# One instruction stream per engine for a two-layer attention and mixture-of-experts kernel, with the opening of layer two written into the close of layer one

## The chip, the cores and the metric

The kernel runs on one core of one Trainium2 chip. The metric is the device time of one execution in microseconds (us); lower is better. Besides the timed runs there is one profiled execution, from which all rows below come. In its views PE is TensorE (PEld its weight loads), DVE is VectorE, ACT is ScalarE, POOL is GpSimd and SP is SyncE; L12 is line 12 of the kernel.

## The reference, cut to what matters

x has 16 batches of 256 tokens with 128 features. Each of two layers computes s and g from the layer-normed x and adds their product to x:

```
x  = x + attn0(layernorm(x)) * silu(moe0(layernorm(x)))     # layer one
x  = x + mem1(layernorm(x))  * silu(moe1(layernorm(x)))     # layer two
```

attn0 is softmax attention with 16 heads of 8. moe0 is two stages, each the sum of the top 2 of 8 experts (128 to 128) without gate weights. mem1 projects x to keys, values and queries, runs a two-matrix memory network (8 to 32 to 8 per head) forward on the keys, takes the gradient of its loss, clips it, makes new matrices from it, and runs the network on the queries. moe1 is two shared and 16 routed experts of width 64, top 4, with softmax gates.

## The kernel before, in words

A batch is one unit of work, 256 tokens as two tiles of 128 partitions. All of x stays on the chip (x_all). Each engine has its own in-order instruction queue, and all ordering between engines is by semaphores: a Signal counts how often a step was done, and now(i) is the count that says that it was done for batch i. Within a layer the steps of several batches are interleaved by hand: each engine runs a function turn(i) for a range of i, which calls the steps of batch i, i+1, i+2 and so on, in a written order. In layer one i runs over TURNS, from -4 to 18; in layer two over TURNS1, from -7 to 20. So the first and last turns of a layer are partly empty: in each the pipeline fills or drains.

The program has three blocks (nc.Block), and between two blocks all engines meet at a barrier.

- Block 1 (L268 to L334) is setup. SP issues x in four quarters, the attention weights behind the first, then the 16 layer-one experts (L277) and the layer-two experts (L278). ACT issues the constants and vectors, those that only layer two needs among them (L293, L294). PE waits for constants, attention weights and experts (L300 to L302). DVE clears some tiles, takes the row statistics of the first quarter (rows, L263), scales the projection weights (L330), and turns the statistics into scale and shift (layer_stats, L230: 18 dependent small instructions with the Newton roots of newton, L189; 21 for layer two).
- Block 2 (L451 to L1006) is layer one. DVE clears mneg (L871), on which ACT waits (L683). ACT normalises (L693), PE transposes (L465) and projects (L481, L493, L503), DVE picks the two experts (pick, L875), SP sends the expert masks through DRAM and back, spread over all partitions (L808, L811), POOL multiplies them into the tokens (L841), PE runs the experts (L597). Attention is in 8 pieces per batch: scores for the maximum (L519), maximum on DVE (L915), scores again transposed (L530), exponential on ACT (L734), product with the values (L561). The statistics of quarters two to four stand in DVE's first turns, their layer_stats after the third (L1005), which is between route (the pick) of batch 1 and the first maximum. Before the last turn but one, DVE runs layer_stats for layer two's first 12 batches and scales its projection weights (second_weights, L336).
- Block 3 (L1126 to L2001) is layer two. DVE sets ms (L1733) and runs layer_stats for the last 4 batches (L1737). ACT normalises (L1503), PE transposes (L1226) and projects (L1265), DVE takes the inverse roots of all norms of several batches in one chain (roots, L1794), multiplies them into keys and queries (L1818); PE transposes these (L1326), ACT copies them (L1551), and PE and ACT run the memory and the experts (up, L1301), whose outputs DVE multiplies with the gates that PE spreads (L1314, L1927). POOL computes the weighted projections, the slope of the activation (slopes, L1192) and the final update (L1198); SP fills default tiles and stores the output.

In blocks 2 and 3 each engine first gives every one of its signals a start count (11 to 25 semaphore increments per engine). The PSUM banks: in layer one, banks 0 to 3 hold the score pieces, 4 and 5 the attention output, 6 and 7 everything small; layer two uses all eight with another division.

## Time and profile before

| what | us |
|---|---|
| median of 3 runs | 916.48 |
| the 3 runs | 909.08, 916.48, 919.28 |
| the profiled execution, its time | 916.66 |
| its span, first to last instruction | 914.9 |
| PE busy, of the span | 789.3 (86%) |
| DVE busy | 654.0 (71%) |
| ACT busy | 553.7 (61%) |
| POOL busy | 267.3 (29%) |
| mean granted TensorE clock | 0.955 of full |

The profiled execution has 1.8 us outside its span (916.66 against 914.9) and lies 0.2 us from the median. Busy time of PE includes waiting inside its pipeline, so a busy PE isn't PE at its peak. Shares over the span are means over stages with different limits; the windows below part them.

### The profile page before, as it was taken

How to read it: one execution, taken by the hardware profiler on the slowest of the kernel's cores; microseconds unless marked ns; L12 is line 12 of the kernel's file. 1: busy time of each engine (PE TensorE's matmuls, PEld its weight loads, DVE VectorE, ACT ScalarE, POOL GpSimd, SP SyncE). 2: the span in 40 equal slices, each digit the busy share in tenths (PEclk: the TensorE clock that was granted, in tenths of full speed). 3: DMA queues.
4: the chain of work that ended last, by engine and by line, in shares of the span. 5: the costliest groups of instructions: out<-in, count | busy, mean ns of one | idle time of the engine just before them, and what ended most of it. 6: DMA issues, size and time to landing. Idle time of an engine off the chain costs nothing. (4 is left out here: it accounts for less than half of the span.)

```text
span 914.9 us, 17183 instructions
## 1 busy us (share of the span) xinstructions
PE 789.3 (86%) x5808; PEld 557.9 (61%) x5808; DVE 654.0 (71%) x1804; ACT 553.7 (61%) x899; POOL 267.3 (29%) x249
## 2 busy tenths in 40 slices
PE   0578999999999999999873799999999999999884
PEld 0346777777777777776641466666666666666653
DVE  4545767666666767666526568888888888888776
ACT  1214555555555555554532778888888888888751
POOL 1114334433444334433410122222222222222110
PEclk9878999999999999999985789999999999999987
DMA  8122122212222122212101000000000000000000
GB/s 285 46 93 70 72 93 93 80 63 93 95 93 76 66 93 94 74 68 93 47 1 44 0 1 10 22 21 21 21 19 11 20 21 16 21 21 22 21 13 18
DMA packets 19334, 48.77 MB, mean 53 GB/s; under 512 B 1712, under 2 KB 14512, under 8 KB 14896
## 3 DMA queue, kind: packets, MB, share of 16 engines
q1 hardware_dynamic: 18672, 45.82, 13.9%
q10 hardware_dynamic: 576, 1.85, 0.6%
q8 instruction: 48, 0.79, 0.4%
q14 instruction: 38, 0.31, 0.1%
HBM read 40.06 MB, written 2.36 MB: 46 GB/s over the span
## 5 line engine op out<-in xcount | busy, mean ns | idle before, releaser
L915 DVE TENSOR_REDUCE mneg<-psum 128x4 fp32r<-128x1024 f32 x128 | 156.8, 1225 | 57.3 <-PE psum L519 56.3
L734 ACT ACTIVATE pT<-psum 128x1024 f32<-128x1024 f32 x128 | 131.1, 1024 | 76.2 <-PE psum L530 75.2
L841 POOL TENSOR_TENSOR xm<-masks,xnT 128x512 f32<-128x512 f32 x64 | 81.4, 1273 | 203.2 <-PE psum L597 173.1
L597 PE MATMUL psum<-xm,wT 128*128 128x256 f32 x512 | 135.3, 399 | 0.0
L841 POOL TENSOR_TENSOR xm<-masks,yT 128x512 f32<-128x512 f32 x64 | 81.3, 1273 | 88.0 <-PE psum L597 85.4
L597 PEld LDWEIGHTS psum<-xm,wT 128*128 128x128 f32 x512 | 93.7, 195 | 17.2 <-issue 0.4
L519 PE MATMUL psum<-kst,qst 32*128 32x256 f32 x512 | 66.0, 333 | 15.3 <-DVE mneg L915 11.6
L1301 PE MATMUL psum<-xnTs,wT 128*128 128x256 f32 x288 | 76.4, 396 | 0.1
L1442 PE MATMUL psum<-actT,wT 128*128 128x256 f32 x288 | 74.4, 391 | 0.0
L519 PEld LDWEIGHTS psum<-kst,qst 32*128 32x128 f32 x512 | 40.5, 188 | 55.2 <-issue 48.4
L1192 POOL TENSOR_TENSOR slope<-slope,bell 128x512 f32<-128x512 f32 x32 | 39.9, 1268 | 106.3 <-DVE bell L1829 106.3
L530 PE MATMUL psum<-qst,kst 32*128 32x256 f32 x512 | 65.2, 328 | 2.8 <-ACT pT L734 2.8
L561 PE MATMUL psum<-pT,v 128*32 128x256 f32 x1024 | 65.8, 384 | 0.3
L1442 PEld LDWEIGHTS psum<-actT,wT 128*128 128x128 f32 x288 | 52.6, 194 | 9.9 <-issue 4.8
L1301 PEld LDWEIGHTS psum<-xnTs,wT 128*128 128x128 f32 x288 | 51.7, 197 | 11.2 <-ACT actT L1612 5.1
L1612 ACT ACTIVATE actT<-psum 128x512 f32<-128x512 f32 (+1 forms) x80 | 43.5, 548 | 10.2 <-PE psum L1301 9.4
L905 DVE SCALAR_TENSOR_TENSOR kst<-psum,cst,khi 128x1024 fp32r<-128x1024 f32 x16 | 20.5, 1284 | 37.7 <-ACT khi L724 37.7
L530 PEld LDWEIGHTS psum<-qst,kst 32*128 32x128 f32 x512 | 41.1, 186 | 6.4 <-issue 4.9
L1198 POOL TENSOR_TENSOR x_all<-x_all,y 128x256 f32<-128x256 f32 x16 | 11.6, 727 | 109.7 <-DVE y L1972 109.7
L1927 DVE TENSOR_TENSOR actT<-psum,actT 128x512 f32<-128x512 f32 x64 | 41.0, 681 | 2.6 <-PE psum L1314 2.6
L1837 DVE TENSOR_TENSOR hh<-h,kmv 128x256 f32<-128x256 f32 x16 | 20.1, 1256 | 29.6 <-ACT hh L1603 29.6
L905 DVE SCALAR_TENSOR_TENSOR qst<-psum,cst,qhi 128x1024 fp32r<-128x1024 f32 x16 | 20.5, 1284 | 28.2 <-ACT qhi L722 28.2
(219 smaller groups left out, 1675.2 us busy)
## 6 DMA issues: line engine op xcount, KB each, us to landing
masks<-mask_rows SPq DMA_DIRECT2D x32, 1024.0 KB, 4.7
nwf<-vec SPq DMA_DIRECT2D x16, 192.0 KB, 2.2
x_all<-in_L_attn_x SPq DMA_DIRECT2D x4, 512.0 KB, 11.4
hz<-zeros SPq DMA_DIRECT2D x16, 128.0 KB, 2.0
out<-x_all SPq DMA_DIRECT2D x16, 128.0 KB, 1.8
wT<-weights SPq DMA_DIRECT2D x1, 1152.0 KB, 9.2
wT<-weights SPq DMA_DIRECT2D x1, 1088.0 KB, 9.9
cst<-consts ACTq DMA_DIRECT2D x1, 834.5 KB, 9.1
```

The source lines that it names most:

```text
L519: ins = nc.tensor.matmul(scr[:, 0, g2, t * S:t * S + S], qst[r:r + 32, a % NQ, j, t * P:t * P + P], kst[r:r + 32, a % NQ, j, :], start=Tru ...
L530: ins = nc.tensor.matmul(scr[:, 1, g2, t * S:t * S + S], kst[r:r + 32, e % NQ, j, t * P:t * P + P], qst[r:r + 32, e % NQ, j, :], start=Tru ...
L561: last = nc.tensor.matmul(oT[32 * g:32 * g + 32, j, :], v1[:, e % NV, H * c + NG * j + g, :], pT[:, (NU * e + 2 * j + 1 - g // 2) % NPT, g ...
L597: last = nc.tensor.matmul(pb[:, 0:S], wT[:, T_EXP + E0 * l + 2 * c + e2, :], xm[:, l, c % 2, e2, :], start=False, stop=(c == NCH - 1 and e ...
L734: nc.scalar.activation(pT[:, (NU * e + u) % NPT, :, :, :].rearrange("p g c n -> p g (c n)"), scr[:, 1, :, :], ACT.Exp).then_inc(probs_read ...
L841: pool.tensor_tensor(xm[:, l, c % 2, :, :], masks[:, l, q, 2 * c:2 * c + 2, :], src.unsqueeze(1).to_broadcast([P, 2, S]), ALU.mult).then_i ...
L905: dve.scalar_tensor_tensor(out=st[:, b % NQ, :, :], in0=src, scalar=cst[:, sel:sel + 1], in1=hi[:, :, :].bitcast(F32), op0=ALU.mult, op1=A ...
L915: dve.tensor_reduce(o, scr[:, 0, :, :].rearrange("p g (t n) -> p g t n", t=TT), AX_X, ALU.max, negate=True).then_inc(max_taken.sem, 1)
L1301: last = nc.tensor.matmul(ph[:, m % 2, c % 2 * S:c % 2 * S + S], wT[:, T_UP + c, :], xnTs[:, k % NXT, :], start=True, stop=True)
L1442: last = nc.tensor.matmul(pf[:, 0:S], wT[:, T_DOWN + c, :], actT[:, g % 2, c, :], start=(c == 0), stop=(c == NC1 - 1))
L1612: nc.scalar.activation(actT[:, k % 2, 2 * m:2 * m + w, :].rearrange("p c n -> p (c n)"), ph[:, m % 2, 0:w * S], ACT.Gelu).then_inc(up_read ...
L1927: dve.tensor_tensor(a, ph[:, c % 2, :], a, ALU.mult).then_inc(gated.sem, 1)
```

## The change

The three blocks become one, so that no barrier stands between setup, layer one and layer two. Each engine gives all signals of both layers their start counts at the beginning. In place of the barriers there are waits for single things: for the first batches' scale and shift (first_normed), the scaled projection weights (setup_made), the experts, and so on.

Setup: DVE now takes statistics and layer_stats of the first quarter ahead of scaling the weights, and does the other three quarters' statistics in between; their layer_stats now follows route of batch 0. The three loads that only layer two needs go to SP's queue, behind a wait for the last quarter of x.

Layer one's turns 15 to 18 and layer two's turns up to -2 (-3 on PE and POOL) are no longer turns: their steps are written out by hand in one list per engine, interleaved. DVE runs layer_stats of layer two's first 12 batches right after turn 14, and that of the last 4 batches after layer two's turn 2. Layer two's PSUM banks are renumbered (pt, pq, pg, pf, ph; px stays) and tiles are allocated in another order, so that what layer two opens with doesn't lie where layer one still works. Functions with one name in both layers got a 2 in layer two. What the steps compute, and the turns that remain, are unchanged but for waits for layer one's last use of a place.

```diff
@@ SP, ACT, PE: setup
+                sp.wait_ge(x_in[XQ - 1], 16)
+                sp.dma_start(wT[:, T_UP:N_T, :], weights[:, T_UP:N_T, :]).then_inc(late_in, 16)
+                sp.dma_start(vec[:, V_LATE:N_V], vectors[:, V_LATE:N_V]).then_inc(late_in, 16)
+                sp.dma_start(cst[:, C_LATE:N_C], consts[:, C_LATE:N_C]).then_inc(late_in, 16)
...
-                act.dma_start(vec[:, V_LATE:N_V], vectors[:, V_LATE:N_V]).then_inc(late_in, 16)
-                act.dma_start(cst[:, C_LATE:N_C], consts[:, C_LATE:N_C]).then_inc(late_in, 16)
...
-                act.wait_ge(dve_turn0, 1)
+                act.wait_ge(first_normed, 1)
...
-                pe.wait_ge(weights_in, 16)
-                pe.wait_ge(experts_in, 16)
@@ PE: project_v, project_q, experts
+                    if b == 0:
+                        pe.wait_ge(weights_in, 16)
...
+                    if b == 0:
+                        pe.wait_ge(setup_made, 1)
...
+                        if n == 0 and l == 0:
+                            pe.wait_ge(experts_in, 16)
+                            pe.wait_ge(setup_made, 2)
@@ DVE: setup
+                dve.tensor_scalar(mneg[:, :, :, :].rearrange("p t j c -> p (t j) c"), ident.unsqueeze(1).to_broadcast([P, TT * NJ, P]), 0.0, None, ALU.mult
+                                  ).then_inc(ch.sem, ch.one())
+                rows(dve, 0)
+                dve.wait_ge(stats_ready, NT // XQ)
+                layer_stats(dve, ch, False, 0, B // XQ)
+                dve.sem_inc(first_normed, 1)
...
+                dve.sem_inc(setup_made, 1)
+                rows(dve, 1)
...
+                rows(dve, 2)
@@ PSUM banks of layer two
-        pt, pq, pg, pf = psum[:, 0, :], psum[:, 1, :], psum[:, 6, :], psum[:, 7, :]
+        pt, pq, pg, pf = psum[:, 6, :], psum[:, 7, :], psum[:, 4, :], psum[:, 5, :]
...
-        ph = psum[:, 4:6, :]
+        ph = psum[:, 0:2, :]
@@ POOL: after turn 14 (z is B - 1, the last batch)
+                update(z - 2)
+                for c in range(NCH):
+                    choose_tokens(z, 1, c)
+                weigh_projections(0)
+                update(z - 1)
+                pool.wait_ge(gT_ready.sem, gT_ready.now(z))
+                targets(0)
+                update(z)
+                pool.wait_ge(stats_ready, 2 * NT)
+                pool.memset(zeros[:, :, :], 0.0).then_inc(zeros_set, 1)
+                for i in TURNS1[5:]:
+                    turn2(i)
@@ PE: after turn 14
+                weigh(z - 1, 0)
...
+                both_scores(B, z, 4, False, False)
+                turn_attention(z - 1)
+                experts(z, 1, 0)
+                turn_tokens2(0)
+                experts(z, 1, 1)
+                unify(z - 1)
+                both_scores(B, z, 5, False, False)
+                project(0)
+                experts(z, 1, 2)
+                turn_tokens2(1)
+                experts(z, 1, 3)
+                weigh(z, 0)
+                both_scores(B, z, 6, False, False)
+                weigh(z, 1)
+                both_scores(B, z, 7, False, False)
+                project(1)
+                weigh(z, 2)
+                weigh(z, 3)
+                turn_kq(0)
+                hidden_keys(0)
+                turn_output(z)
+                first_output(0)
+                up(0, 0)
+                turn_attention(z)
+                turn_first(0)
+                up(0, 1)
+                up(0, 2)
+                unify(z)
+                turn_gates(0)
+                up(0, 3)
+                up(0, 4)
+                for i in TURNS1[5:]:
+                    turn2(i)
@@ ACT: after turn 14
+                probs(z, 2)
+                normalise2(0)
+                probs(z, 3)
+                attention_copy(z - 1)
+                normalise2(1)
+                probs(z, 4)
+                tokens_copy2(0)
+                probs(z, 5)
+                scale_projections(0)
+                projection_squares(0)
+                gate_tanh(z)
+                probs(z, 6)
+                gate_inputs(0)
+                tokens_copy2(1)
+                probs(z, 7)
+                scale_projections(1)
+                projection_squares(1)
+                output_copy(z)
+                router_exp(0)
+                kqT_copy(0)
+                keys_gelu(0)
+                attention_copy(z)
+                first_copy(0)
...
+                for i in TURNS1[6:]:
+                    turn2(i)
@@ DVE: turns of layer one, and after turn 14
+                for i in TURNS[:-4]:
                     turn(i)
+                    if i == TURNS[1]:
+                        rows(dve, 3)
+                        dve.wait_ge(stats_ready, NT)
+                        layer_stats(dve, late, False, B // XQ, B)
+                        dve.sem_inc(rest_normed, 1)
+                dve.wait_ge(stats_ready, NT + BE * TT)
+                layer_stats(dve, late, True, 0, BE)
+                dve.sem_inc(early_normed, 1)
+                attention(z - 1)
+                place_maxima(z, 1)
...
+                read_projections(0)
+                sum_squares(0)
+                gate(z)
+                roots(0)
+                keys_queries(0)
+                pick2(0)
+                read_projections(1)
...
+                first_sums(0)
+                statistics(z - 2)
+                gate_hidden(0, 0)
+                statistics(z - 1)
+                statistics(z)
+                for i in TURNS1[6:]:
+                    turn2(i)
+                    if i == TURNS1[9]:
+                        dve.wait_ge(stats_ready, 2 * NT)
+                        layer_stats(dve, late, True, BE, B)
+                        dve.sem_inc(late_normed, 1)
```

## Rows read from the trace of the kernel before

**Rows 1.** Windows: busy time and (instructions) by engine, granted clock, DMA share, GB/s
```profile
0.00:22.51 22.51, 0.00 (x0) 0.00 (x1) 9.44 (x52) 2.36 (x4) 4.06 (x8) 1.00 0.87 289
43.81:67.35 23.54, 16.78 (x66) 11.62 (x66) 11.24 (x19) 4.30 (x8) 3.76 (x3) 0.70 0.24 90
93.53:119.17 25.64, 25.27 (x218) 18.70 (x220) 17.50 (x38) 14.22 (x20) 9.97 (x8) 1.00 0.22 84
447.40:473.16 25.76, 21.99 (x214) 13.78 (x213) 6.42 (x12) 11.81 (x14) 6.37 (x6) 0.87 0.10 42
473.16:491.38 18.22, 3.13 (x20) 2.10 (x19) 11.03 (x52) 3.44 (x7) 1.04 (x2) 0.71 0.03 12
491.38:515.62 24.24, 17.42 (x52) 9.49 (x53) 11.93 (x53) 12.42 (x27) 3.44 (x4) 0.65 0.09 33
612.80:636.70 23.90, 22.05 (x149) 15.22 (x148) 20.70 (x64) 20.02 (x37) 5.81 (x7) 1.00 0.06 20
```

**Rows 2.** Timeline of the start: start, duration, engine, line, out<-in [idle before, releaser]
```profile
5.70 1.65 DVE L266 BATCH_NORM_STATS2 stats<-x_all 128x6 f32<-128x128 f32 x8
...
9.04 0.15 DVE L235 TENSOR_TENSOR nt<-stats 128x8 f32<-128x8 f32 x1
...
20.85 0.69 DVE L871 TENSOR_SCALAR mneg<-cst 128x1024 fp32r<-128x1024 f32 x1 [8.39 <-issue]
...
21.58 0.88 ACT L693 ACTIVATE xn<-x_all,shift,nrm 128x128 f32<-128x128 f32 x2 [17.43 <-DVE mneg L871]
...
25.75 0.17 DVE L877 TENSOR_TENSOR work<-psum,vec 128x16 f32<-128x16 f32 x1 [2.52 <-PE psum L481]
```

**Rows 3.** Timeline up to the first maximum of layer one
```profile
33.73 1.28 DVE L905 SCALAR_TENSOR_TENSOR qst<-psum,cst,qhi 128x1024 fp32r<-128x1024 f32 x1 [3.28 <-ACT qhi L722]
...
34.71 2.50 POOL L841 TENSOR_TENSOR xm<-masks,xnT 128x512 f32<-128x512 f32 x2 [30.07 <-DMA masks<-mask_rows]
...
38.92 0.19 DVE L235 TENSOR_TENSOR nt<-stats 128x24 f32<-128x24 f32 x1
...
43.81 1.23 DVE L915 TENSOR_REDUCE mneg<-psum 128x4 fp32r<-128x1024 f32 x1 [0.22 <-DVE shift L259]
```

**Rows 4.** DMA issues of the whole run: count, KB each, median us to landing
```profile
masks<-mask_rows SPq DMA_DIRECT2D x32, 1024.0 KB, 4.7
...
wT<-weights SPq DMA_DIRECT2D x1, 1152.0 KB, 9.2
...
cst<-consts ACTq DMA_DIRECT2D x1, 834.5 KB, 9.1
vec<-vectors ACTq DMA_DIRECT2D x1, 705.0 KB, 7.2
```

**Rows 5.** Timeline from the end of layer one into layer two
```profile
470.91 2.25 PE L561 MATMUL psum<-pT,v 128*32 128x256 f32 x32
...
488.44 1.65 ACT L1503 ACTIVATE xn<-x_all,shift,nrm 128x128 f32<-128x128 f32 x4 [11.27 <-issue]
...
489.00 0.17 DVE L235 TENSOR_TENSOR nt<-stats 128x8 f32<-128x8 f32 x1
...
492.99 0.17 DVE L259 SCALAR_TENSOR_TENSOR shift<-mean,nrm 128x8 f32<-128x8 f32 x1
...
503.93 0.58 ACT L1551 ACTIVATE kqT<-psum 128x512 f32<-128x512 f32 x1
...
515.62 0.71 PE L1314 MATMUL psum<-maskT,sel 128*128 128x256 f32 x4 [0.56 <-ACT actT L1612]
...
519.07 0.28 DVE L1806 SCALAR_TENSOR_TENSOR xr<-ms,cst 128x129 f32<-128x129 f32 x1
```

**Rows 6.** Timeline: a projection of layer two at a higher clock
```profile
519.97 1.77 PE L1265 MATMUL psum<-w_pro,xnTs 128*128 128x448 f32 x4 [1.69 <-ACT xnTs L1511]
```

**Rows 7.** Timeline: one DVE instruction alone, and beside POOL's L1192
```profile
512.07 0.42 DVE L1837 TENSOR_TENSOR hh<-h,kmv 128x256 f32<-128x256 f32 x1 [6.50 <-ACT hh L1603]
...
626.60 1.41 DVE L1837 TENSOR_TENSOR hh<-h,kmv 128x256 f32<-128x256 f32 x1 [1.45 <-ACT hh L1603]
```

More of the change, by code:

```diff
@@ new lines, in turn_kq @@
+                def turn_kq(k):
+                    if not here(k):
+                        return
+                    if k == 0:
+                        pe.wait_ge(gT_ready.sem, gT_ready.now(B - 1))
+                    pe.wait_ge(kq_ready.sem, kq_ready.now(k))
+                    pe.wait_ge(*last_user((h2_ready, k - 3), (h1_ready, k - 1)))
+                    for m in range(2):
+                        for t in range(TT):
+                            last = nc.tensor.transpose(pq[:, m * S + t * P:m * S + t * P + P], kq[:, k % NKQ, t, m * D:m * D + D], ident)
+                    last.then_inc(kq_turned.sem, 1)
@@ new lines, in second_output @@
+                def second_output(n):
+                    if not here(n):
+                        return
+                    pe.wait_ge(nw1_ready.sem, nw1_ready.now(n))
+                    pe.wait_ge(qhid_read.sem, qhid_read.now(n))
+                    pe.wait_ge(*last_user((h1_ready, n + 2), (h2_ready, n - 1)))
+                    for c in range(NJ):
+                        last = nc.tensor.matmul(pq[BD * c:BD * c + BD, 0:S], nw1[:, BD * c:BD * c + BD], aTq[:, c, :],
+                                                start=True, stop=True)
+                    last.then_inc(h2T_made.sem, 1)
@@ new lines, in gradient_0 @@
+                def gradient_0(g):
+                    if not here(g):
+                        return
+                    pe.wait_ge(dh1_ready.sem, dh1_ready.now(g))
+                    for h in range(2):
+                        for t in range(TT):
+                            last = nc.tensor.matmul(pg[64 * h:64 * h + 64, G0:G0 + HW], kq[:, g % NKQ, t, 64 * h:64 * h + 64],
+                                                    dh1[:, h, t, :], start=(t == 0), stop=(t == TT - 1))
+                    last.then_inc(g0_made.sem, 1)
@@ L793, in turn, with normalise2 @@
                     probs(e, 6)
-                for i in TURNS:
-                    turn(i)
-            @block.sync
-            def _(sp):
-                written = Steps(rows_out)
-                def spread(n, l):
+                def normalise2(f):
+                    if not here(f):
+                        return
+                    act.wait_ge(*((early_normed, 1) if f < BE else (late_normed, 1)))
+                    act.wait_ge(xn1_turned.sem, xn1_turned.now(f - 2))
+                    for t in range(TT):
+                        m = f * TT + t
+                        nc.scalar.activation(xn2[:, f % 2, t, :], x_all[:, f, t, :], ACT.Identity, scale=nrm[:, 0, m:m + 1],
+                                             bias=shift[:, m:m + 1]).then_inc(xn1_ready.sem, 1)
@@ L813, in turn @@
[L813 to L826 removed]
+                    act.wait_ge(nw_turned.sem, nw_turned.now(n))
+                    act.wait_ge(h2T_made.sem, h2T_made.now(n - 1))
@@ L875, in pick @@
+                dve.wait_ge(table_loaded, 1)
+                dve.wait_ge(ch.sem, ch.value())
+                dve.sem_inc(setup_made, 1)
+                rows(dve, 2)
+                late, picks = Steps(dve_late), [Steps(dve_route[l]) for l in range(2)]
                 def pick(n, l, src, read):
```

1546 lines of the change are left out of this document (759 added, 787 removed).

## The prediction

> **What bounds the kernel now.** I read the granted clock first (0.955 over the span), then the busy time by window, because the mean over the span hides two holes. In the middle of layer one PE is busy for 25.3 of 25.6 us at full clock, and nothing off PE sets the end there; in the middle of layer two no engine is full, PE 22.1 and DVE 20.7 of 23.9 us [rows 1]. The change alters neither kind of turn. It alters the stretches around them: from 0 to 22.5 us PE does nothing; from 43.8 to 67.4 it is busy for 16.8 of 23.5 us at clock 0.70; from 473.2 to 491.4 it is busy for 3.1 of 18.2 us, and from 491.4 to 515.6 for 17.4 of 24.2 us at clock 0.65, so about half of that time at the lower of its two levels [rows 1]. Then I read the timeline through both holes.
>
> At the start DVE's first layer_stats begin at 9.04; DVE is idle for 8.39 us before the clearing of mneg at 20.85, with no releaser but "issue", which is the barrier (PE holds it until the experts have landed); ACT's first pass waits for that until 21.58 [rows 2]. Later the layer_stats of three quarters stand from 38.92 up to 0.22 us before the first maximum at 43.81 [rows 3].
>
> At the passage the last products of attention end at 473.16 (470.91 + 2.25), ACT is idle for 11.27 us before layer two's first pass at 488.44, and then a single batch goes through a chain of dependent steps, without other work beside it: ACT's copy of the transposed keys at 503.93, the first gate products at 515.62, the second batch's roots at 519.07 [rows 5].
>
> **The start, step by step.** DVE clears mneg (0.69) before the statistics, which therefore begin at 5.70 + 0.69 = 6.4 and end at 8.05. layer_stats took from 9.04 to 12.46 (20.85 less the idle 8.39), 3.4 us, so scale and shift are ready at 11.5, and ACT starts at 11.6 instead of 21.58: 10.0 us earlier [rows 2]. The path then goes over PE and ACT to the pick of batch 0, which DVE began at 25.75 [rows 2] and could begin at 15.8. But now DVE does, after 11.5, six weight scalings, two quarters' statistics (1.65 each by [rows 2]) and three small steps for the expert bias, about 5.2 us (I allow 1.9 for the nine small ones, 0.2 each by the small instructions of [rows 2]), so it comes to the pick at 16.8. The shift is 9.0 us from there on. Next, the last quarter's statistics and layer_stats take 1.65 + 4.7 us (38.92 to 43.59, [rows 3]) after the pick, that is from about 18.4 to 24.7; the first strips, at 33.73 before, are due at 24.7. They just fit, and the 4.9 us between 38.92 and 43.81 leave the path: the first maximum comes at 43.81 - 9.0 - 4.9 = 30.0. **Term one: -13.8 us.** Bounds: -9.0 if the layer_stats collide and nothing of their 4.9 us is won; -18 if, besides, the clock of 0.70 after 43.8 [rows 1], with PE then idle for a shorter time ahead of it, rises and gives back 4 us of the 16.8 us of products.
>
> A moved load can undo some of this. The three loads for layer two, 1152, 834.5 and 705 KB [rows 4], were partly on ACT's queue and now stand on SP's, ahead of the first mask transfers, and all wait for x. Before, 22.5 us carried 289 GB/s, 6.5 MB [rows 1]; I see no hole that the new wait would open, since the 1 MB of experts is still under way then, so the loads end at about 21 us. The first masks are written at about 19.5; with the 4.7 us of the second transfer [rows 4] they are spread by 26 to 27, and POOL's first multiplication, at 34.71 before [rows 3], is needed by 28.7, just before the first maximum ends that lets the second score piece start. That leaves 2 us, and the price is nothing up to there. At the other end, if the masks came no earlier than before, term one shrinks by 34.7 - 28.7 = 6 us.
>
> The Trainium skill speaks against this edit ("DMA: Bandwidth & Descriptors", section "Queues, rings and completion order"): descriptors of one queue are consumed in ring order on each engine, while two queues take turns. By it the masks queue behind all three loads instead of beside two of them. No run here shows two such transfers in one queue; by the rule alone the 6 us would be lost.
>
> **The passage, step by step.** What was after the barrier now lies in the 25.8 us of layer one's turn 15, where DVE is busy for 6.4 us and ACT for 11.8 [rows 1]. DVE's layer_stats for 12 batches (21 instructions; 18 took 4.7 us in [rows 3], so 5.4) start after turn 14's last maximum, some 5 us into that window, and end some 5 us later. attention of batch 14 is queued behind them and is late by under 1 us, which PE doesn't see, as its transposes come four score pieces later. The weight scalings follow in idle time too. The start counts of the signals move to the wait for the constants, which is idle anyway.
>
> PE is the engine of that stretch that has little room (22.0 of 25.8 us), and what is put on it counts: two projections at 1.77 us [rows 6] and two pairs of transposes, 0.5 each by the columns (256 against 896): 4.5 us, with 0.5 for waits between them, 5 us. So the last attention products end at 478.2 in the times of before. The rest of the chain to the keys (scaling, squares, inverse roots, weighting by POOL) runs meanwhile on DVE, ACT and POOL, and I find it done by 476.5, before PE comes to turn_kq. Then 0.5 for the transposes and 0.9 for the attention copy ahead of it on ACT (two passes of [rows 2]): the copy of the keys starts at 479.6 instead of 503.93, 24.3 us earlier. From it to the first gate product it was 11.7 us [rows 5]; in this stretch now also stand the transposes of attention's output and the last steps of batch 15 (16 products of 128 columns, 2 us by [rows 6]) and ACT's copy for them; against that PE's clock should not be at 0.65 any more. I take 12.7, so the gates come at 492.3, 23.3 us earlier; two of DVE's statistics come between, 0.6 us on the path. **Term two: -22.7 us** at the roots of 519.07. Bounds: -11.3, the bare idle time of ACT, if batch 0's chain isn't overlapped at all; -28, if the stretch from 473.16 to 515.62 shrinks to the 20.5 us that PE is busy in it [rows 1], less a third for the clock.
>
> **What is paid later.** The layer_stats of the last 4 batches took 4.2 us, from 489.00 to 493.16, beside the first projection, off the path [rows 5]. They now stand in DVE's queue between two turns of layer two. There DVE is idle only 2 to 3 of 23.9 us [rows 1], most of it in one wait of 1.45 us for ACT's squares (626.60 in [rows 7]), which itself follows from DVE's gradient earlier in the same turn; so a delay goes round, and the next steps queued behind (the gates of the next batch, which PE's down products need) are late by all of it. **Term three: +4.2 us**, between 2.7 (the 1.45 us wait absorbs its part) and 6.2.
>
> The upper end of that is a collision: one DVE instruction that takes 0.42 us alone took 1.41 beside POOL's slopes [rows 7], and two such are possible among 21. The Trainium skill explains it ("SBUF — State Buffer", the section on the shared port pair: GpSimd and a DVE instruction with two SBUF inputs exclude each other, and the later one blocks). The trace agrees, 1.41 against 0.42.
>
> **The sum.** 916.66 - 13.8 - 22.7 + 4.2 = 884.4 us for the profiled execution, which stands 0.2 us from the median: 884.4.
>
> **The rivals.**
>
> *Only the waits go.* If the opening of layer two collides with PE's queue (an in-order queue: a projection that waits for ACT holds up layer one's score pieces behind it) so that the chain of batch 0 isn't hidden, term two is -11.3: 916.66 - 13.8 - 11.3 + 4.2 = 895.8. For it: PE has under 4 us free there. Against it: DVE and ACT have 19 and 14 us free [rows 1].
>
> *The masks come late.* Term one is -7.8: 890.4. For it: the late loads are in their queue now. Against it: 2 us of room, and loads that by their bytes end at 21 us.
>
> *The clock pays as well.* With shorter holes PE stays at its higher level: term one -18, term two -26: 916.66 - 18 - 26 + 4.2 = 876.9. For it: clocks of 0.70, 0.71 and 0.65 stand only around the holes [rows 1].
>
> *Slower: POOL and DVE block each other in layer two.* Layer two's turns are entered with another offset between DVE and POOL. POOL is busy for 5.8 us a turn, of which DVE pays about 1.0 now [rows 7]; if all of it fell on DVE's chain, a turn would cost up to 4.8 us more, and 16 turns 77 us: 961. It decides from 32.3 / 16 = 2.0 us a turn. Against it: POOL's steps in a turn are released by DVE's own, so the offset should settle as before.
>
> *It doesn't do what it says:* a wait that was set for a place in memory or PSUM holds an engine as long as the barrier did. Then only the start's 13.8 us less 4.2 are won: 907.
>
> **Chances.** The forecast 0.62, only the waits 0.14, late masks 0.08, clock 0.09, no gain at the passage 0.03, slower 0.04. The likeliest case's own range is 879 to 891 (its terms' smaller uncertainties, about 6 us together). To hold 8 in 10, with the clock's case below and the first rival above, and 4 us for the spread of runs (909 to 919 before), I give 873 to 899. A measurement of this kernel can tell about 1% from no change, 9 us: faster than 907 is 0.92, within it 0.04, slower 0.04.
>
> **What would show it.** Right: the first normalising pass on ACT at about 11.6, the first maximum at 30, POOL's first multiplication by 29; no idle time over 5 us on PE around 465 (before's 478); the first gate products 37 us earlier than 515.62, at 478.5; one turn of layer two, the third, 4 us longer than its neighbours of 23.9. Wrong: a POOL start after 30 (the masks), PE gaps between the last score pieces (the collisions), or turns of layer two above 24.5 us. Turns of layer one should keep 25.6 us.

## The result, and the profile after

| | median us | lowest to highest | ratio to before, 95% interval |
|---|---|---|---|
| predicted | 884.4 | 873 to 899 | |
| measured | 881.85 | 881.21 to 883.16 | 0.9636 [0.9579, 0.9694] |
| the same kernel, second time | 883.62 | 883.4 to 885.26 | 0.9626 [0.961, 0.9642] |
| the same kernel, third time | 884.11 | 881.05 to 890.16 | 0.9635 [0.9604, 0.9666] |

The total came out as forecast, but it is a sum of errors that cancel, so the hit is in part luck. The profiled execution of after has a span of 879.7 us, 35.2 less than before, at a mean granted clock of 0.968 (0.955 before). Its windows below are cut at places that both traces have (the first, ninth and last maximum of layer one, the roots of layer two), so that each row has a partner before. Columns are as in [rows 1]: start and end, length, busy time and instructions of PE, PEld, DVE, ACT and POOL, granted clock, DMA share, GB/s. First after:

```profile
30.38:56.05 25.67, 17.73 (x86) 12.54 (x85) 15.38 (x33) 5.08 (x10) 5.02 (x4) 0.79 0.22 83
...
434.64:453.82 19.18, 15.70 (x117) 10.64 (x112) 11.34 (x41) 12.11 (x18) 6.32 (x6) 0.91 0.00 1
453.82:475.40 21.58, 17.91 (x140) 11.28 (x136) 15.38 (x58) 16.80 (x31) 3.52 (x6) 1.00 0.02 5
475.40:495.80 20.40, 15.72 (x109) 10.54 (x110) 16.40 (x51) 17.15 (x30) 4.89 (x6) 1.00 0.13 45
543.43:572.57 29.14, 23.08 (x145) 15.98 (x144) 24.22 (x85) 20.59 (x37) 5.53 (x6) 0.92 0.06 21
572.57:599.15 26.58, 25.12 (x153) 17.29 (x152) 20.21 (x63) 19.61 (x36) 6.06 (x7) 0.90 0.04 14
599.15:623.04 23.89, 22.05 (x149) 15.24 (x148) 20.69 (x64) 20.00 (x37) 5.81 (x6) 1.00 0.06 20
814.58:839.75 25.17, 22.36 (x142) 15.53 (x141) 17.74 (x52) 16.07 (x28) 4.57 (x5) 0.86 0.06 19
```

The partners in the trace of before (first turn; last maximum to roots 0, 1 and 2; the drain's first turn; the partner of the two long turns is a quiet turn as in [rows 1], 23.9 us):

```profile
43.81:72.27 28.46, 20.14 (x84) 14.27 (x85) 15.39 (x32) 5.09 (x10) 3.76 (x3) 0.68 0.20 75
...
451.02:498.25 47.23, 25.50 (x189) 15.74 (x183) 18.94 (x82) 16.74 (x25) 7.56 (x8) 0.78 0.06 22
498.25:519.07 20.82, 16.49 (x64) 9.81 (x64) 10.86 (x37) 12.75 (x24) 2.35 (x3) 0.68 0.00 1
519.07:542.00 22.93, 18.38 (x109) 12.01 (x110) 15.64 (x52) 17.57 (x30) 4.72 (x5) 0.85 0.00 1
...
852.93:876.13 23.20, 20.04 (x142) 14.28 (x141) 18.23 (x51) 15.95 (x28) 4.55 (x5) 1.00 0.06 20
```

A turn of layer two is counted here from one start of the root chain to the next, so turn -1 goes from roots 1 to roots 2 and turn 2 from roots 4 to roots 5. The reader is to see four things. The first turn took 25.67 instead of 28.46 us, with PE busy for less time at a higher clock (0.79, 0.68). From the last maximum to the roots of batch 2 it was 47.23 + 20.82 + 22.93 = 90.98 us, and is 19.18 + 21.58 + 20.40 = 61.16. Two turns of layer two, not one, are too long: 29.14 and 26.58. And the drain's first turn lost 1.97 us at clock 0.86.

| part | predicted us | profile after, us |
|---|---|---|
| start up to the first maximum (43.81, 30.38) | -13.8 | -13.4 |
| first turns of layer one (up to the last maximum) | 0 | -3.0 |
| passage, last maximum to roots 2 | -22.7 | -29.8 |
| late scale and shift, turns 2 and 3 | +4.2 | +8.0 |
| drain of layer two (to the last roots, 906.81 and 871.70) | 0 | +3.2 |
| sum | -32.3 | -35.0 |

The other 0.2 us of the 35.2 lie in the turns between and in the end.

The start and the passage, in the timeline after (to be held against [rows 2, 3, 5]):

```profile
12.13 0.88 ACT L1256 ACTIVATE xn<-x_all,shift,nrm 128x128 f32<-128x128 f32 x2 [7.86 <-DVEq L1658]
...
27.08 2.48 POOL L579 TENSOR_TENSOR xm<-masks,xnT 128x512 f32<-128x512 f32 x2 [21.61 <-DMA masks<-mask_rows]
...
30.38 1.22 DVE L1722 TENSOR_REDUCE mneg<-psum 128x4 fp32r<-128x1024 f32 x1
...
449.31 1.77 PE L955 MATMUL psum<-w_pro,xnTs 128*128 128x448 f32 x4
...
460.84 0.59 ACT L1419 ACTIVATE kqT<-psum 128x512 f32<-128x512 f32 x1
...
471.62 0.71 PE L1006 MATMUL psum<-maskT,sel 128*128 128x256 f32 x4 [0.62 <-ACT actT L1482]
...
475.40 0.32 DVE L1873 SCALAR_TENSOR_TENSOR xr<-ms,cst 128x129 f32<-128x129 f32 x1
```

ACT's first pass, POOL's first multiplication and the first maximum stand where the prediction put them (11.6, by 29, 30.0). Layer two's first projection now runs at 449.31, in the middle of layer one's last products. The copy of the keys is 43.1 us earlier than 503.93 and the gate products 44.0 earlier than 515.62; 16.4 of that come from the start.

The late scale and shift, in the timeline after:

```profile
564.31 0.16 DVE L254 TENSOR_TENSOR nt<-stats 128x8 f32<-128x8 f32 x1
...
568.28 0.17 DVE L278 SCALAR_TENSOR_TENSOR shift<-mean,nrm 128x8 f32<-128x8 f32 x1
...
569.33 0.58 PE L1006 MATMUL psum<-maskT,sel 128*128 128x256 f32 x1 [4.09 <-DVE actT L1994]
```

21 instructions take 4.15 us, as predicted (4.2). They stand between two products of DVE for which PE waits, so PE is idle for 4.09 us. The windows around that show what follows:

```profile
566.00:568.00 2.00, 0.00 (x0) 0.00 (x0) 1.62 (x10) 0.00 (x0) 0.00 (x0) 0.91 0.00 0
568.00:578.00 10.00, 8.67 (x25) 6.47 (x26) 7.62 (x24) 5.36 (x7) 2.07 (x3) 0.51 0.11 34
578.00:580.00 2.00, 2.00 (x11) 1.77 (x10) 0.66 (x4) 1.81 (x4) 0.00 (x0) 1.00 0.00 0
```

From the end of the wait at 569.33 to about 578 PE has the lower of its two levels, and then 1.00 again. The Trainium skill has this case ("TensorE: Matmul & The Clock Gate", section "HAM oscillation — how this bites in real kernels"): a wait of PE between products can let the gate fall back, and the products after it run at half rate. The trace agrees: 0.51 from 568 to 578, behind a wait of 4.09 us.

### The profile page after: what moved, and what is told of

Same layout as the page of the kernel before. It is cut to its first block, busy times and chain, and to the rows that moved or that the text cites. A ratio compares the mean times of both kernels' runs of the same rounds, so it can differ in the third digit from the quotient of the medians.

```text
span 879.7 us, 17179 instructions
## 1 busy us (share of the span) xinstructions
PE 781.5 (89%) x5808; PEld 554.5 (63%) x5808; DVE 653.4 (74%) x1804; ACT 552.5 (63%) x899; POOL 267.6 (30%) x249
## 4 chain that ended last, share of the span: by engine, by line
PE 50%; DVE 31%; issue 11%; ACT 7%; DVEq 1%; DMA 0%; POOLq 0%; POOL 0%; ACTq 0%
PE psum L824 12%; PE psum L785 7%; PE psum L743 6%; PE psum L717 4%; DVE mneg L1722 4%; PE psum L727 3%; DVE actT L1994 3%; PE psum L991 3%; PE psum L754 3%; ACT pT L1297 2%; DVE hh L1904 2%; PE psum L771 1%; PE psum L844 1%; PE psum L802 1%; DVE rinv L244 1%
## 5 line engine op out<-in xcount | busy, mean ns | idle before, releaser
L991 PE MATMUL psum<-xnTs,wT 128*128 128x256 f32 x288 | 73.7, 386 | 0.3 <-ACT aTq L1528 0.2
L785 PEld LDWEIGHTS psum<-pT,v 128*32 128x32 f32 x1024 | 28.2, 109 | 20.7 <-ACT pT L1297 1.8
L1712 DVE SCALAR_TENSOR_TENSOR qst<-psum,cst,qhi 128x1024 fp32r<-128x1024 f32 x16 | 20.5, 1283 | 25.7 <-ACT qhi L1285 25.7
```

The costliest lines, as they stand in the source:

```text
L785: last = nc.tensor.matmul(oT[32 * g:32 * g + 32, j, :], v1[:, e % NV, H * c + NG * j + g, :], pT[:, (NU * e + 2 * j + 1 - g // 2) % NPT, g ...
L991: last = nc.tensor.matmul(ph[:, m % 2, c % 2 * S:c % 2 * S + S], wT[:, T_UP + c, :], xnTs[:, k % NXT, :], start=True, stop=True)
L1712: dve.scalar_tensor_tensor(out=st[:, b % NQ, :, :], in0=src, scalar=cst[:, sel:sel + 1], in1=hi[:, :, :].bitcast(F32), op0=ALU.mult, op1=A ...
```

## The experiments

Two theories for the 8.0 us. One: the stall is paid as 4.2, and then again through the clock. Two, the prediction's: a delay goes round once and is paid once; what is above it are waits that ring on between DVE and ACT. Four kernels ran on one chip.

**The changed kernel again** (no edit).

> The changed kernel once more, on the chip of the next three, as their measure. Both theories: median 881.9 us (881.2 to 883.2 was seen), the roots of batches 5 and 6 29.1 and 26.6 us behind the ones before them where a quiet turn takes 23.9, and the granted clock down to 0.92 and 0.90 in these two turns. If instead the loss of 3.2 us in layer two's drain, with its clock of 0.86, was an accident of one execution, the drain's first turn is back at 23.2 us and clock 1.00 here.

Measured 883.62 us. Turns 2 and 3 in this execution:

```profile
546.40:575.58 29.18, 23.09 (x145) 15.96 (x144) 24.26 (x84) 20.61 (x37) 5.54 (x6) 0.92 0.07 21
575.58:602.23 26.65, 25.19 (x153) 17.28 (x152) 20.23 (x63) 19.62 (x36) 6.07 (x7) 0.90 0.04 14
817.83:841.03 23.20, 20.05 (x142) 14.27 (x141) 18.27 (x52) 15.95 (x28) 4.56 (x5) 1.00 0.06 20
```

The two long turns repeat to within 0.07 us between these two executions. In the third (the run named further below) PE's wait is again 4.10 us and turn 2 takes 29.17 us, but turn 3 only 25.10:

```profile
576.29:601.39 25.10, 23.64 (x153) 16.68 (x152) 20.22 (x63) 19.60 (x36) 6.06 (x7) 0.95 0.04 15
```

So what follows the stall isn't the same each time. The drain's first turn is back at 23.20 and 1.00: of thirteen profiled executions of the changed kernel and its variants three had it at 25.1 to 25.2 and 0.86, so that loss belongs to an execution and not to the change. The rest of the drain's loss, 1.3 us in the first execution and 1.8 in this one, stays unexplained. Turn -1 (roots 1 to 2) took 22.97 us at 0.85 here instead of 20.40 at 1.00; so the passage is -26.8 in this execution and -29.8 in the first. The parts of the table are -13.4, -3.1, -26.8, +8.1 and +1.8 in this execution.

**Without the late scale and shift.**

```diff
-                layer_stats(dve, late, True, 0, BE)
+                layer_stats(dve, late, True, 0, B)
...
-                        layer_stats(dve, late, True, BE, B)
                         dve.sem_inc(late_normed, 1)
```

> Left out: layer two's own scale and shift for the last 4 batches, which are normalised with values from layer one's statistics instead; the 21 small instructions after turn 2 are gone. Theory one (the stall costs itself, 4.2 us, and then again about as much, because PE's clock falls after it and PE works at half speed for some 10 us): turns 2 and 3 take 23.9 us each at clock 1.00, and the time falls by 8.0 us against the changed kernel, to 873.9. Theory two (the prediction's: a delay goes round once): it falls by 4.2 us, to 877.7, and one of the two turns stays above 25 us.

Measured 878.38 us (877.63 to 882.38), ratio 0.9574 [0.9549, 0.96], 5.2 under the changed kernel beside it, so by the total nearer to theory two (877.7) than to theory one (873.9). The two turns:

```profile
555.24:579.48 24.24, 22.26 (x149) 15.13 (x148) 20.69 (x64) 20.06 (x37) 5.81 (x6) 1.00 0.06 21
579.48:603.37 23.89, 22.04 (x149) 15.21 (x148) 20.69 (x63) 20.00 (x37) 5.81 (x6) 1.00 0.06 20
```

In the turns 29.18 + 26.65 - 24.24 - 23.89 = 7.7 us are gone, for 4.15 us of instructions: theory one's size. In this execution, the slowest of the four at 882.38 us, it doesn't show in the total, because the first maximum was 1.3 us late and the first two turns of layer one took 28.38 and 29.70 us at 0.62 and 0.81 (25.53 and 26.30 in the changed kernel beside it), where nothing was edited.

**PE kept busy during the stall.**

```diff
+                    if i == TURNS1[9]:
+                        pe.wait_ge(xn1T_ready.sem, xn1T_ready.now(h - 1))
+                        for _ in range(9):
+                            nc.tensor.matmul(pt[:, 0:S], ident, wT[:, 0:2, :].rearrange("p a n -> p (a n)"), start=True, stop=True)
                     spread_gates(k, 3)
```

> The 21 instructions stay where the change put them; PE, which waits there for 4.1 us, does nine products of 256 columns meanwhile whose result nobody reads. Theory one: the clock stays at 1.00 in turns 2 and 3, the roots of batch 5 stay some 4 to 5 us late, but those of batch 6 come 23.9 us after them: 877.9, so 4 us less than the changed kernel. Theory two (the second 2.7 us are waits that ring on between DVE and ACT, not the clock): 881.9 or a little above.

```profile
547.10:575.63 28.53, 26.34 (x167) 18.40 (x166) 24.15 (x84) 20.05 (x37) 5.80 (x6) 1.00 0.05 18
575.63:599.51 23.88, 22.04 (x149) 15.21 (x148) 20.68 (x63) 19.99 (x37) 5.80 (x6) 1.00 0.06 20
```

The turns tell the theories apart. DVE's stall is unchanged and turn 2 still takes 28.53 us, but the clock stays at 1.00 and turn 3 is quiet: 2.77 + 0.65 = 3.4 of the 8.0 us beside it were the clock. The other 4.65 are the stall. Against the third execution the clock's part is 1.9 (1.22 + 0.64), so it varies while the stall does not. The totals don't tell them apart: the median is 881.81 us (877.73 to 882.96), ratio 0.9596 [0.9563, 0.9629], where theory one had said 877.9 and theory two 881.9; it is 1.8 us below the changed kernel, and the two intervals overlap.

**Spread over several turns.** The same instructions, five at a time from turn 1 on, in front of DVE's wait for ACT's squares, which [rows 7] shows as 1.45 us.

```diff
                     bells(g)
+                    some_late(i)
                     first_sums(k)
```

> The same 21 instructions, five a turn in turns 1 to 5, put in front of DVE's 1.45 us wait for ACT's squares. Theory one: no PE stall of over 1 us comes from them, the clock stays at 1.00 and nearly all of the 8.0 us comes back: 874.5, turns 1 to 5 at 23.9 to 24.1 us. Theory two (DVE has no room, so their 4.2 us are paid wherever they stand): 881, that is turns 1 to 5 longer by 0.8 us each.

Measured 882.51 us (877.12 to 883.6), ratio 0.9599 [0.9566, 0.9631]. Turns 1 to 4 take 25.31, 25.01, 25.25 and 25.61 us at clock 1.00, so 5.5 us too long together against 23.98 for turn 1 and 23.88 for the others, more than the 4.15 that the instructions need alone. Neither theory said that. The timeline says why:

```profile
586.91 0.17 DVE L295 TENSOR_SCALAR nrm<-nrm 128x16 int32<-128x16 int32 x1
...
587.08 2.50 POOL L723 TENSOR_TENSOR slope<-slope,bell 128x512 f32<-128x512 f32 x2 [6.51 <-DVE bell L1987]
587.12 1.26 DVE L301 TENSOR_TENSOR newt<-nrm 128x16 f32<-128x16 f32 x1
...
588.41 1.20 DVE L307 TENSOR_TENSOR newt<-newt,nrm_in 128x16 f32<-128x16 f32 x1
...
589.54 1.10 POOL L699 TENSOR_TENSOR prow<-pro,vec 128x512 f32<-128x512 f32 x1
...
589.64 1.01 DVE L315 TENSOR_SCALAR newu<-newt 128x16 f32<-128x16 f32 x1
```

An instruction on 16 columns that takes 0.17 us takes 1.26, 1.20 and 1.01 here, each until one of POOL's instructions ends (the 2.50 us are two). DVE's wait is not free room: it is just when POOL, released by DVE's own step before, works on its slopes. The Trainium skill explains it ("SBUF — State Buffer", section "SBUF: two separate sides"): the pair of ports that DVE and GpSimd share is an exclusive lock, taken by a DVE instruction that reads two inputs from SBUF or runs in a two-port mode, and the later one waits out the whole instruction of the other. The trace agrees, 1.26 against 0.17.

**Put where nothing waits.** This kernel and the runs seq, stats_back and warm below were taken on another chip, without the changed kernel on it; their totals are held against it through the ratio to before. The first ten instructions in two halves in turn -1, before two waits of DVE; the roots as 16 columns more of the chain that runs anyway; two instructions behind it.

```diff
+                    w = NMS + NLATE if k == 2 else NMS
+                    newton(dve, rt, (rinv[:, 0:w], xr[:, 0:w], scratch[:, 0:w], scratch2[:, 0:w]))
...
+                    if i == -1:
+                        dve.wait_ge(stats_ready, 2 * NT)
+                        next(late_steps)
                     bells(g)
...
                     pick2(f)
+                    if i == -1:
+                        next(late_steps)
                     hidden_gradient(g)
```

> Nothing is left out. The late scale and shift are made in another way: their first ten instructions in two halves in front of two waits of DVE in turn -1 (1.45 and 1.29 us in the run before), the roots as 16 more columns of the root chain that runs anyway for batch 2, two instructions behind it. Theory one (what costs is an instruction in a full stretch of DVE, beside POOL's slopes or in front of PE's gates; here none of that): turns 2 and 3 take 23.9 us at clock 1.00, turns -1 and 0 are at most 0.8 us longer together, and the time is 7.3 us under the changed kernel: 876. Theory two (the 4.2 us are paid wherever they stand): 880.

Measured 880.3 us (875.61 to 883.06), ratio 0.9577 [0.9545, 0.9609]: by the total theory two's 880 was met, not theory one's 876.

```profile
505.69:529.73 24.04, 21.85 (x148) 15.14 (x147) 20.01 (x63) 19.49 (x37) 5.20 (x6) 1.00 0.03 10
553.70:577.58 23.88, 22.04 (x149) 15.21 (x148) 20.68 (x63) 20.00 (x37) 5.79 (x6) 1.00 0.06 21
577.58:601.47 23.89, 22.05 (x149) 15.22 (x148) 20.69 (x64) 20.00 (x37) 5.80 (x6) 1.00 0.06 20
```

The two turns are quiet, and turn 0 is 0.4 us longer (24.04, 23.67 in the changed kernel). In these turns all 8.0 us but 0.4 are back, with nothing left out. The total got less. This execution, the slowest of the four, had first turns of 25.95 and 31.70 us at 0.76 and 0.73; and the drain's first turn took 23.54 us, 0.35 more than the quiet 23.20, as in the two later runs of this kernel and its variant.

**What the barrier was worth alone.** All turns of layer one, then all of layer two, in one program:

```diff
-                for i in TURNS[:-4]:
+                for i in TURNS:
                     turn(i)
...
-                for i in TURNS1[5:]:
+                for i in TURNS1:
                     turn2(i)
```

The same on every engine, with the written lists gone; on DVE what stood in its list outside the turns is back at its old places, both layer_stats of layer two among it.

> One program without barriers and with the changed start, but all turns of layer one and then all turns of layer two, no step of one among those of the other; the late scale and shift stand between, as before the change. The first maximum stays at 30.4. Prediction's bound for the bare waits: 11.3 us won at the passage, so 918.5 - 16 - 11.3 = 891. Rival (the barrier's price is the chain of one batch and not the barrier): about 2 us won, 901. Either way the granted clock at the passage is 0.6 to 0.8 again, as before the change, and the interleaving is worth the rest of the 29.9 us.

Measured 895.25 us (895.03 to 899.22), ratio 0.9755 [0.9734, 0.9777]. The first maximum is at 30.72. From the last maximum to the roots of batch 2:

```profile
435.02:478.50 43.48, 24.84 (x189) 15.13 (x183) 19.90 (x82) 16.81 (x25) 7.90 (x8) 0.78 0.07 23
478.50:496.59 18.09, 13.20 (x64) 7.94 (x64) 10.75 (x38) 12.63 (x24) 2.36 (x3) 0.88 0.01 2
496.59:519.52 22.93, 18.30 (x109) 12.19 (x110) 15.62 (x51) 17.64 (x30) 4.71 (x5) 0.85 0.00 1
```

84.50 us, against 90.98 before and 64.23 in the changed kernel's second execution. So barrier, start counts and waits for everything were worth 6.5 us, and the interleaving 20.3, with the earlier place of layer_stats in it. Both expectations missed, 11.3 and 2. Of ACT's idle time of 11.27 us [rows 5] 6.85 stay without a barrier:

```profile
467.63 1.65 ACT L1314 ACTIVATE xn<-x_all,shift,nrm 128x128 f32<-128x128 f32 x4 [6.85 <-DVEq L1985]
```

What ACT waits for at L1985 is the layer_stats of layer two's first 12 batches, which DVE runs from 462.43 to 467.53, behind layer one's last products: their place in the order, not the barrier, holds it. The pass comes 32.61 us after the last maximum instead of 37.42, so 4.8 us earlier; the rest of the 6.5 lies behind it, where the turn to the roots of batch 1 has clock 0.88 instead of 0.68.

**The start's parts.** The third layer_stats back behind layer one's third turn; the edit took the last quarter's statistics along.

```diff
-                    if i == TURNS[1]:
+                    if i == TURNS[2]:
                         rows(dve, 3)
                         dve.wait_ge(stats_ready, NT)
                         layer_stats(dve, late, False, B // XQ, B)
```

> The layer_stats of quarters two to four go back behind the third of layer one's turns, where they stood before the change; the rest is the changed kernel. Prediction's sub-term: the first maximum comes 4.9 us later, at 35.3, and the time is 888.5. Rival (POOL's masks, there at 27.1, and PE's experts set the first turn, not DVE): the first maximum is later but the 16th maximum is not, and the time stays at 883.

Measured 890.84 us (887.95 to 894.01), ratio 0.9694 [0.9662, 0.9726]. The first maximum is at 37.03, 6.65 us later than 30.38: the moved block takes 5.6 us (1.7 for the statistics, which the expectation had left out, and 3.9 for layer_stats up to the maximum, 1.0 less than expected, since the 4.9 of before held one instruction of 1.15 us beside POOL), and 1.0 is a collision told of at the end. The 16th maximum behind it is 9.1 us late (91.33, 82.21), the first turn having clock 0.68 besides (28.06 us). So the place of these small instructions is on the path, and the rival falls.

And the late loads:

```diff
-                sp.wait_ge(x_in[XQ - 1], 16)
                 sp.dma_start(wT[:, T_UP:N_T, :], weights[:, T_UP:N_T, :]).then_inc(late_in, 16)
-                sp.dma_start(vec[:, V_LATE:N_V], vectors[:, V_LATE:N_V]).then_inc(late_in, 16)
-                sp.dma_start(cst[:, C_LATE:N_C], consts[:, C_LATE:N_C]).then_inc(late_in, 16)
...
+                act.dma_start(vec[:, V_LATE:N_V], vectors[:, V_LATE:N_V]).then_inc(late_in, 16)
+                act.dma_start(cst[:, C_LATE:N_C], consts[:, C_LATE:N_C]).then_inc(late_in, 16)
```

> Layer two's vectors and constants (705 and 834.5 KB) go to ACT's queue again, without a wait for x; the 1152 KB stay on SP's. Prediction: the queue of these loads is no matter, the masks aren't on the path: the first maximum within 1 us of 30.4, the time within 2 us of the changed kernel. Rival, by ring order in one queue: the masks land 2 to 6 us earlier here; that helps the time only if POOL's first multiplication (27.1) is waited for by the first scores. Rival on the other side: the loads now share the engines with x and the experts, scale and shift come later, and the first maximum is 1 to 3 us late.

Measured 882.38 us, ratio 0.9601 [0.9581, 0.9621]; the changed kernel beside it 884.11. POOL's first multiplication:

```profile
27.49 2.50 POOL L576 TENSOR_TENSOR xm<-masks,xnT 128x512 f32<-128x512 f32 x2 [21.98 <-DMA masks<-mask_rows]
```

27.49, against 27.57 in the changed kernel beside it, and the first maximum at 30.73 against 30.80. The queue makes no difference here, on either side. In the changed kernel's third execution the masks' two transfers are issued at

```profile
20.31 0.34 SPq L510 DMA_DIRECT2D mask_rows<-maskT  x1
22.75 0.35 SPq L513 DMA_DIRECT2D masks<-mask_rows  x1
```

and in loads_act at 20.31 and 22.63. The loads are still moving at the first of these (427 GB/s from 20.0 to 20.5) and over soon after (95 GB/s from 21.0 to 21.5, 2 from 22.0 to 22.5). From the first transfer to the second it is 2.44 and 2.32 us, where it is 1.30 for later batches. So the masks lost about 1 us at this place, with all loads in one queue and with two of them in the other, and POOL's first multiplication still stands ahead of the 28.7 by which the prediction needed it.

**Products that hold the clock.** 18 products in PE's waits of the start:

```diff
+                def keep_busy(n):
+                    for _ in range(n):
+                        nc.tensor.matmul(oT[:, 0, :], ident, wT[:, 0:2, :].rearrange("p a n -> p (a n)"), start=True, stop=True)
```

> PE does 18 products of 256 columns that nobody reads, in four of its waits of the start (6 behind the first projection, 3 in front of the first scores, 4 and 5 later in the first turn). Theory one (the first turn, 25.5 to 28.4 us, is stretched by PE's lower clock after its idle start): the granted clock from 30 to 60 us is 1.00, the 16th maximum comes 3 to 5 us earlier, and the time is 879 to 881. Theory two (DVE's and ACT's chain sets the first turn): the clock rises, but the 16th maximum stays at 82.3.

Measured 885.84 us (881.48 to 887.97), ratio 0.9637 [0.9607, 0.9666], the changed kernel's being 0.9626 to 0.9636: nothing won. Layer one's first two turns, here and (second fence) in the changed kernel's second execution:

```profile
30.56:55.05 24.49, 19.50 (x104) 14.60 (x105) 15.31 (x33) 5.30 (x10) 5.01 (x4) 0.93 0.23 87
55.05:83.84 28.79, 25.81 (x198) 18.30 (x196) 16.05 (x35) 12.37 (x18) 9.93 (x8) 0.88 0.20 75
```

```profile
30.38:55.91 25.53, 17.57 (x86) 12.44 (x85) 15.38 (x33) 5.08 (x10) 5.03 (x4) 0.79 0.24 84
55.91:82.21 26.30, 24.28 (x200) 16.90 (x198) 16.07 (x35) 12.61 (x18) 9.95 (x8) 0.95 0.23 82
```

The first turn gained 1.0 us at a higher clock and the second lost 2.5 at a lower one: in this execution the fall lies in a turn in which PE has more to do. That the products moved it there is not shown: late_out and late_wide, without any such products, had that turn at 29.70 and 31.70 us. Neither theory holds as it was put.

**Side by side, and the version that beats both.** On one chip, together with the run of the loads above: the changed kernel, late_wide, and late_wide with six such products in turn -1.

> The changed kernel beside the next three, as their measure: 881.5 to 885.5 us, as in eight executions so far, at a mean clock of 0.961 to 0.971.

> The kernel of late_wide once more, on the same chip as the changed kernel. If the late scale and shift cost 8.1 us in the changed kernel (two turns of 29.2 and 26.6 where 23.9 is quiet) and 0.4 here, its median lies 5 to 8 us under it, at 876 to 879, the rest being the clock of the start; if the gain of 3.3 us seen across two chips was all, it is at 880.

> late_wide, and PE does six products of 256 columns that nobody reads in its two waits of turn -1 (1.2 and 2.0 us). If these waits are what lowers the clock in that turn (0.85 in five of nine profiled executions, 22.97 us instead of 20.4), the turn takes 20.4 to 21.5 us at clock 1.00 and the median is 1 to 2 us under late_wide's. If, as in the first turn of layer one, the fall is only put off, one of the next two turns has it instead, and the median is the same.

```diff
+                    if h == 2:
+                        keep_busy2(2)
                     project(h)
...
+                    if f == 1:
+                        keep_busy2(4)
                     turn_kq(f)
```

The changed kernel took 884.11 us (three of its six executions above the 885.5 expected, up to 890.16), late_wide 881.22 (ratio 0.9593 [0.9575, 0.9611]), with the six products 877.37 (876.32 to 878.56, ratio 0.9553 [0.9537, 0.957]). The last beats before by 4.5% and the changed kernel (0.9635 [0.9604, 0.9666]) by about 6.7 us. Turn -1 with the products, and without them in the run beside it:

```profile
477.22:498.70 21.48, 17.86 (x120) 12.07 (x119) 17.89 (x61) 17.16 (x30) 4.91 (x6) 1.00 0.12 43
```

```profile
478.57:501.61 23.04, 18.38 (x109) 12.15 (x110) 17.04 (x61) 17.44 (x30) 4.89 (x6) 0.85 0.11 40
```

1.6 us, and the next turn is the same (24.05 both times), so here the fall did not come back later. Two cautions. The medians differ by 3.9 us, more than the 1 to 2 expected; in the profiled executions 2.7 us of difference lie in the first turn (25.96 at 0.76, 28.65 at 0.69), where the two kernels are the same. And late_wide's first execution had turn -1 at 21.47 and clock 1.00 without any such product. That the six products hold the clock there in every execution is likely from the narrow times, and not shown. late_wide alone won 2.9 us in the medians where 5 to 8 were expected, though its two turns are quiet in this execution too (23.90 us each); its first turn took the 28.65 us just named.

## Why the prediction came out as it did

**Term one (the start, -13.8).** Right in mechanism and size: -13.4 at the first maximum. ACT's pass came 9.45 earlier (forecast 10.0), the pick 8.2 (9.0), and the layer_stats that leave the path were confirmed by putting them back. That the masks hold nothing up was right (27.08, loads_act). Its bound, in which the clock after the first maximum rises and gives back 4 us, was about true in the first execution, -3.0 behind the first maximum; but late_spread had a first turn of 28.32 us at 0.68, as before. This part is a draw of each execution.

**Term two (the passage, -22.7).** Right in mechanism, too small by 4 to 7 us. Three of its numbers failed. PE was charged 5 us for the work put into layer one's end; the attention products end at 459.74, that is 3.0 later than the start's shift of 16.4 would have them. From the copy of the keys to the gate products 12.7 were forecast "against that PE's clock should not be at 0.65 any more", and it was 471.62 - 460.84 = 10.8, at 1.00 (second window of the passage above): the clock was named and then not priced. And the sum ended at roots 1; from there to roots 2 another 2.5 us were won in the first execution (20.40, 22.93), none in the second and third (22.97, 22.98), so these 2.5 are luck. The lower bound, -11.3, was too good: it put all of ACT's idle time down to the barrier, and seq shows 6.5.

**Term three (+4.2, up to 6.2).** The step that failed is "the next steps queued behind (the gates of the next batch, which PE's down products need) are late by all of it", as the whole price. The delay itself was right, 4.65 with the clock held (late_busy). What it left out is that a wait of 4.09 us on PE lowers PE's clock, and that cost 3.4 more in the first two executions and 1.9 in the third. The upper bound looked for a collision with POOL, which did not happen at that place; late_spread shows that it would have at the place next to it.

**The rivals and the signs.** "Only the waits go" did not happen: batch 0's chain is hidden, and PE's longest wait from 459 to 472 is 1.16 us. The masks did not come late. POOL and DVE did not block each other in the steady turns, which kept 23.9 us. "The clock pays as well" was a part of the truth in each term and had the wrong sign in the third and at the end: where holes closed the clock was higher, and behind the new hole it was lower. One of the prediction's signs of being wrong came true, two turns of layer two above 24.5 us where one 4 us longer was forecast.

**The sum** was near because 9.7 and 7.0 us met: 2.6 and 7.1 us more were won than forecast in terms one and two, and 3.8 and 3.2 us lost in term three and in the drain. That they nearly cancel is luck.

Three readings in the working are off without moving the sum. A mean clock of 0.65 between levels of 1.00 and 0.50 is the lower one for 70% of the time, not about half. 43.81 - 9.0 - 4.9 is 29.9. And the row that the transposes are priced from has four products of 448 columns, so 1792 and not 896; yet the two pairs took 0.63 and 0.38 us after, so the 0.5 each was right.

## What to carry to other kernels

A stall on the engine that feeds TensorE can have two prices, its own length and the products that then run at the lower clock; here 4.65 and, depending on the execution, 1.9 to 3.4 us, and the second can be seen only in the granted clock of the windows behind it. Before small instructions are put into an engine's wait, look at what another engine does in that very wait: DVE's 1.45 us beside POOL's slopes were no room, and 16 more columns on a chain that runs anyway were nearly free. And when two schedules are interleaved, separate by a run what the barrier was worth from what the overlap is worth: 6.5 and 20.3 us here. Look there too at what the first engine waits for once the barrier is gone: here 6.85 us, for small instructions of DVE.

## What the runs showed that was not expected

The time of one and the same kernel moves with the mean granted clock of the execution: six executions on one chip went from 881.05 us at 0.970 to 890.16 at 0.955. Between the profiled executions the difference lies in a few stretches, the first two turns of layer one, turn -1, turn 3 and the drain; the slowest left no profile. An edit worth 3 to 8 us can be read from its own turns and hardly from three totals. In six executions with the late scale and shift where the change put them, turn 2 took 29.14 to 29.18 us; turn 3 behind it took 26.6 in four and 25.1 to 25.3 in two.

DVE's pick of batch 1 falls between two multiplications of POOL at the start, by a few tenths of a microsecond. In four of thirteen profiled executions (late_out, late_wide, wide_busy, stats_back) it starts a little too early, and the first maximum is about 1.0 to 1.3 us late, at 31.6 to 31.7 (37.03 in stats_back) instead of 30.2 to 30.8 in the other executions with the changed start. So in the timeline of late_wide:

```profile
28.59 1.27 POOL L606 TENSOR_TENSOR xm<-masks,xnT 128x512 f32<-128x512 f32 x1
...
29.08 0.80 DVE L398 COPY find<-eight 128x4 f32<-128x4 f32 x1
...
30.43 1.26 POOL L606 TENSOR_TENSOR xm<-masks,xnT 128x512 f32<-128x512 f32 x1 [0.57 <-PE psum L851]
30.44 1.36 DVE L1717 TENSOR_SCALAR mask<-rest 128x16 f32<-128x16 f32 x2
```

The copy of 4 columns takes 0.80 us and ends with POOL's first piece; that pushes the two mask instructions into the next one (1.36 us). In the changed kernel's second execution the copy starts at 29.46, 0.4 us later, and they take 0.20 and 0.25. Before the change the pick fell into the same gap, between the multiplication of [rows 3], which ends at 37.21, and the next.
